# A recurrence in two fp16 halves beside a mixture of experts: the high half is computed four steps ahead, and the f32 state is written to PSUM

## The diff under test

The high half of step n + 4 is made in step n. Its products with `Wh_hi` use the same weight loads as the low half's products of step n: `hi` and `lo` become parts of one tile, and one matmul takes four columns, two of the low half and two of the high half, into the columns of step n and of step n + 4. The products of the high half with `Wh_lo` are made for two steps at once. Pre-activations lie in two banks in place of three, and the f32 tanh writes its result into the third. ScalarE makes the f32 tanh first, then the high one; one semaphore counts both halves. `UNITS` goes from 14 to 16, counted without the two small products of each step.

```diff
-UNITS, FIRST_UNITS, FIRST_STEPS = 14, 24, 6
+UNITS, FIRST_UNITS, FIRST_STEPS = 16, 24, 6
+LEAD = 4
...
-        hi = sb("hi", [P, 2, 2, P], F16)
-        lo = sb("lo", [P, 2, 2, P], F16)
-        h32 = sb("h32", [P, 8], F32)
+        halves = sb("halves", [P, 2, 2, 2, P], F16)
+        lo = halves[:, :, 0]
+        hi = halves[:, :, 1]
+        half_cols = halves[:].rearrange("p i h k (t b) -> p (i h k t) b", b=B)
...
-        xw = bank[0:3]
+        xw = bank[0:2]
+        h32 = bank[2][:, 0:4 * B]
...
-            def hi_products(n):
-
-                blk, tt = divmod(n - 1, STEPS)
-                pe.wait_ge(s_hi, n - FIRST + 1)
-                for w in (wh_hi, wh_lo):
-                    for m in range(2):
-                        for k in range(2):
-                            mm = pe.matmul(preact(n)[:, B * m:B * m + B], w[:, k, m * P:(m + 1) * P],
-                                           hi[:, blk % 2, k, B * tt:B * tt + B], start=False, stop=False,
-                                           skip_group_check=True)
+            def chain_products(n):
+
+                ahead = n + LEAD < N
+                for k in range(2):
+                    mv, mv_order = pair_cols(at_half(0, k, n - 1), at_half(1, k, n + LEAD - 1))
+                    for m in range(2):
+                        dst, dst_order = bank_pair(n, m)
+                        w = wh_hi[:, k, m * P:(m + 1) * P]
+                        if ahead and mv_order == dst_order:
+                            mm = pe.matmul(dst, w, mv, start=False, stop=False, skip_group_check=True)
+                            continue
...
+            def small_products(n, m, k):
+
+                w = wh_lo[:, k, m * P:(m + 1) * P]
+                cols = xw[bank_of(n)][:, column(n):column(n) + 4 * B]
+                dst = cols.rearrange("p (t c b) -> p t c b", c=2, b=B)[:, :, m, :]
+                if n % STEPS:
+                    at = at_half(1, k, n - 1)
+                    pe.matmul(dst, w, half_cols[:, at:at + 2, :], start=False, stop=False, skip_group_check=True)
+                    return 1
...
+            def next_small(n, seeding):
+
+                if n // 2 * 2 + 2 >= N:
+                    return 0
...
+                m = n % 2
+                return sum(small_products(n // 2 * 2 + 2, m, k) for k in range(2)) - 2
...
-                if n + 1 < N:
-                    hi_products(n + 1)
-                else:
-                    pe.wait_ge(s_hi, T + 1)
-                pe.wait_ge(s_lo, n - FIRST + 1)
-                for m in range(2):
-                    for k in range(2):
-                        mm = pe.matmul(preact(n)[:, B * m:B * m + B], wh_hi[:, k, m * P:(m + 1) * P],
-                                       lo[:, pi, k, B * pt:B * pt + B], start=False, stop=False, skip_group_check=True)
-                mm.then_inc(s_pre, 1)
-                units = 0
+                pe.wait_ge(s_half, halves_before(n))
+                chain_products(n).then_inc(s_pre, 1)
...
+                units = next_small(n, seeding)
...
-                if n + 1 < N:
-                    hi_of(n + 1)
                 act.wait_ge(s_pre, n - FIRST + 1)
                 act.activation(h32[:, 4 * (tt % 2):4 * (tt % 2) + 4], preact(n), ACT.Tanh,
                                scale=1 / SCALE).then_inc(s_h32, 1)
+                if n + LEAD < N:
+                    hi_of(n + LEAD)
...
                 v.tensor_tensor(lo[:, i, :, B * tt:B * tt + B],
                                 h32[:, 4 * (tt % 2):4 * (tt % 2) + 4].rearrange("p (c b) -> p c b", c=2),
-                                hi[:, i, :, B * tt:B * tt + B], ALU.subtract).then_inc(s_lo, 1)
+                                hi[:, i, :, B * tt:B * tt + B], ALU.subtract).then_inc(s_half, 1)
```

More of the change, by code:

```diff
@@ L78, in build @@
     BIG = 1.0e6
-    SEEDS = -(-STEPS // 3) * 2 * B
+    SEEDS = STEPS // 2 * 2 * B
     assert KC == 2 and B == 2 and HC * R * 2 == 512 and (N - START) % PERIOD == 0 and START - FIRST > 2 * NCH
@@ L82, in build @@
     assert FIRST * B == R and N - (NBLK - 1) * STEPS == FIRST
+    assert LEAD == 4 and STEPS % 8 == 0 and SEEDS == P
     rows_dram = nc.dram_tensor("expert_rows", (E * REGION, ROWP), F32, kind="Internal").ap()
@@ L272, in build @@
         s_pre = sem("preact")
-        s_hi = sem("h_hi")
         s_h32 = sem("h_full")
-        s_lo = sem("h_lo")
+        s_half = sem("h_hi_and_h_lo")
         s_lg = sem("logits")
@@ L312, in preact, with bank_of, column, halves_before @@
         def preact(n):
+            c = column(n)
+            return xw[bank_of(n)][:, c:c + 2 * B]
+        def bank_of(n):
+            return n // 2 % 2
+        def column(n):
             blk, t = divmod(n, STEPS)
-            c = blk % 2 * P + t // 3 * 2 * B
-            return xw[n % 3][:, c:c + 2 * B]
+            return blk % 2 * P + t // 4 * 4 * B + t % 2 * 2 * B
+        def halves_before(n):
+            return 2 + min(n + LEAD - FIRST, T) + n - FIRST
         def fixed(v):
@@ L422, in xw_mm @@
                 w, xpart = ((wx_hi, x_hi), (wx_hi, x_lo), (wx_lo, x_hi))[n % 3]
-                t0 = (r - blk * STEPS) % 3
-                steps = len(range(t0, STEPS, 3))
                 c = blk % 2 * P
-                dst = xw[r][:, c:c + P].rearrange("p (t c b) -> p t c b", c=2, b=B)[:, 0:steps, m, :]
-                mv = xpart[:, k, :].rearrange("p (t b) -> p t b", b=B)[:, t0:STEPS:3, :]
+                dst = xw[r][:, c:c + P].rearrange("p (s t c b) -> p s t c b", t=2, c=2, b=B)[:, :, :, m, :]
+                mv = xpart[:, k, :].rearrange("p (s r t b) -> p s r t b", r=2, t=2, b=B)[:, :, r]
                 return pe.matmul(dst, w[:, k, m * P:(m + 1) * P], mv, start=False, stop=False, skip_group_check=True)
@@ L432, in next_xw @@
                 each = 1 if blk else 2
-                n = tt - x_hi_at(blk) - 2
-                if n == 0:
+                begin = x_hi_at(blk) + 2
+                if tt == begin:
                     pe.wait_ge(s_xlo, blk + 2)
[L436 to L439, removed]
-                        mm.then_inc(s_xw, 1)
-                    return each
@@ L442, in next_xw @@
-                return 0
-            def hi_products(n):
-                blk, tt = divmod(n - 1, STEPS)
-                pe.wait_ge(s_hi, n - FIRST + 1)
-                for w in (wh_hi, wh_lo):
-                    for m in range(2):
-                        for k in range(2):
-                            mm = pe.matmul(preact(n)[:, B * m:B * m + B], w[:, k, m * P:(m + 1) * P],
-                                           hi[:, blk % 2, k, B * tt:B * tt + B], start=False, stop=False,
-                                           skip_group_check=True)
-                mm.then_inc(s_zh, 1)
+                if tt < begin:
+                    return 0
@@ new lines, in next_xw, with pair_cols @@
+                r = 1 - bank_of(tt)
+                done = each * sum(bank_of(u) == bank_of(tt) for u in range(begin, tt))
+                other = each * sum(bank_of(u) != bank_of(tt) for u in range(begin, tt))
+                for k in range(done, min(done + each, 12)):
+                    mm = xw_mm(blk + 1, r, k)
+                    if k == 11 and other >= 12:
+                        mm.then_inc(s_xw, 1)
+                return max(min(each, 12 - done), 0)
+            def pair_cols(at, to):
+                return half_cols[:, min(at, to):max(at, to) + 1:max(at, to) - min(at, to), :], at < to
@@ new lines, in at_half, with bank_pair @@
+            def at_half(h, k, n):
+                blk, t = divmod(n, STEPS)
+                return ((blk % 2 * 2 + h) * 2 + k) * STEPS + t
+            def bank_pair(n, m):
+                at, to = (column(n) // B + m, column(n + LEAD) // B + m)
+                cols = xw[bank_of(n)][:].rearrange("p (c b) -> p c b", b=B)
+                return cols[:, min(at, to):max(at, to) + 1:max(at, to) - min(at, to), :], at < to
+            def chain_products(n):
+                ahead = n + LEAD < N
+                for k in range(2):
+                    mv, mv_order = pair_cols(at_half(0, k, n - 1), at_half(1, k, n + LEAD - 1))
+                    for m in range(2):
+                        dst, dst_order = bank_pair(n, m)
[3 more added lines that the diff above has]
+                            continue
+                        if ahead:
+                            pe.matmul(preact(n + LEAD)[:, B * m:B * m + B], w,
+                                      half_cols[:, at_half(1, k, n + LEAD - 1), :], start=False, stop=False,
+                                      skip_group_check=True)
+                        mm = pe.matmul(preact(n)[:, B * m:B * m + B], w, half_cols[:, at_half(0, k, n - 1), :],
+                                       start=False, stop=False, skip_group_check=True)
+                return mm
@@ new lines, in early_products @@
+            def early_products(n):
+                for k in range(2):
+                    for m in range(2):
```

(76 more changed lines are left out.)

## The program it belongs to

```
xW = einsum('ntd,dh->nth', x, Wx) + b          # x (2, 1024, 256), H = 256
h_t = tanh(xW_t + h_{t-1} @ Wh)                # 1024 steps, batch of 2
logits = h @ gate_w.T                          # 8 experts, the top 2, softmax of the two
out = x + sum over experts of weight * (silu(h @ wg.T) * (h @ wu.T)) @ wd.T
```

## Baseline

| what | value |
| --- | --- |
| time, median of three runs | 834.11 us (833.47 to 836.25) |
| the profiled execution's span | 832.7 us |
| TensorE busy | 778.1 us, 93% |
| ScalarE busy | 527.2 us, 63% |
| VectorE busy | 447.4 us, 54% |
| granted TensorE clock, mean | 0.901 |
| first f32 tanh, first SiLU, last f32 tanh start at | 9.3, 167.5, 757.8 us |
| from 60 to 150 us: TensorE busy, granted clock | 68.33 of 90 us, 0.50 |
| from 170 to 400 us: TensorE busy, granted clock | 229.96 of 230 us, 1.00 |

### Its profile

How to read it: one execution, slowest core, us unless ns; L and a number is a source line. 1 busy time by engine, 2 the same in 40 slices (tenths; PEclk the granted TensorE clock), 3 DMA queues, 4 the chain that set the end, 5 groups by cost and what they waited for, 6 DMA issues and landing times.

```text
span 832.7 us, 49926 instructions
## 1 busy us (share of the span) xinstructions
PE 778.1 (93%) x21094; PEld 750.1 (90%) x21094; DVE 447.4 (54%) x2572; ACT 527.2 (63%) x2839; POOL 139.3 (17%) x134
## 2 busy tenths in 40 slices
PE   8777777799999999999999999999999999999894
PEld 5666666699999999999999999999999999999894
DVE  5776767545454545454554545455554545456552
ACT  5777777656666656666666666666666666665452
POOL 1010000102112110212121120212020121213332
PEclk7555555599999999999999999999999999999998
DMA  5676666501111111111111110112011111112211
GB/s 145 190 205 192 190 194 182 194 10 33 23 31 32 21 32 20 40 23 30 23 37 23 29 30 16 40 20 43 17 33 23 30 33 21 28 18 40 36 30 25
DMA packets 35662, 49.55 MB, mean 60 GB/s; under 512 B 5712, under 2 KB 22096, under 8 KB 35408
## 3 DMA queue, kind: packets, MB, share of 16 engines
q1 hardware_dynamic: 27200, 36.53, 15.5%
q0 software_dynamic: 7968, 9.58, 7.7%
q10 hardware_dynamic: 272, 0.26, 0.1%
HBM read 35.57 MB, written 12.88 MB: 58 GB/s over the span
## 4 chain that ended last, share of the span: by engine, by line
PE 82%; DMA 5%; ACT 5%; DVE 4%; issue 3%; POOL 1%; POOLq 0%; SPq 0%; ACTq 0%
PE bank L535 26%; PE bank L451 19%; PE bank L615 16%; PE bank L557 13%; ACT h L791 3%; DVE lo L1119 3%; PE bank L566 3%; DMA arena<-w_all 3%; PE bank L428 2%; DMA out<-y_sb,place_now 1%; PE bank L514 1%; PE bank L506 1%; DMA expert_rows<-rows,slot 1%; ACT w_hi L776 1%; PE bank L642 1%
## 5 line engine op out<-in xcount | busy, mean ns | idle before, releaser
L1119 DVE TENSOR_TENSOR lo<-h,hi 128x4 f16<-128x4 f32 x1024 | 168.5, 165 | 340.3 <-ACT h L791 326.6
L783 ACT ACTIVATE hi<-bank 128x4 f16<-128x4 f32 x1024 | 177.4, 173 | 222.0 <-PE bank L451 188.4
L615 PE MATMUL bank<-lo,wh_hi 128*128 128x2 f16 x4096 | 258.4, 167 | 29.7 <-DVE lo L1119 26.2
L451 PE MATMUL bank<-hi,wh_hi 128*128 128x2 f16 x4096 | 251.7, 165 | 6.6 <-ACT hi L783 5.6
L451 PE MATMUL bank<-hi,wh_lo 128*128 128x2 f16 x4096 | 245.3, 163 | 0.0
L615 PEld LDWEIGHTS bank<-lo,wh_hi 128*128 128x128 f16 x4096 | 174.6, 98 | 45.8 <-DVE lo L1119 42.3
L451 PEld LDWEIGHTS bank<-hi,wh_hi 128*128 128x128 f16 x4096 | 199.9, 99 | 12.5 <-ACT hi L783 8.5
L791 ACT ACTIVATE h<-bank 128x4 f32<-128x4 f32 x1024 | 178.2, 174 | 33.2 <-PE bank L615 29.6
L451 PEld LDWEIGHTS bank<-hi,wh_lo 128*128 128x128 f16 x4096 | 177.6, 97 | 0.0
L535 PE MATMUL bank<-x_T,w_hi 128*128 128x128 f16 (+1 forms) x1856 | 154.2, 206 | 3.0 <-issue 1.8
L557 PE MATMUL bank<-arena,w_hi 128*128 128x128 f16 (+1 forms) x1600 | 139.7, 208 | 0.5 <-issue 0.5
(11 more groups left out here) (147 smaller groups left out, 1188.5 us busy)
## 6 DMA issues: line engine op xcount, KB each, us to landing
arena<-w_all SPq DMA_DIRECT2D x96, 256.0 KB, 3.0
xrow<-expert_rows SPq DMA_DIRECT2D x82, 66.0 KB
early<-xT SPq DMA_DIRECT2D x17, 128.0 KB
expert_rows<-pad SPq DMA_DIRECT2D x8, 132.0 KB
expert_rows<-rows,slot POOLq DMA_INDIRECT x64
out<-y_sb,place_wide POOLq DMA_INDIRECT x30
out<-y_sb,place_now POOLq DMA_INDIRECT x20, 3.0
arena<-wh_in ACTq DMA_DIRECT2D x1, 256.0 KB, 3.8
```

Source lines behind the costliest of these rows:

```text
L451: mm = pe.matmul(preact(n)[:, B * m:B * m + B], w[:, k, m * P:(m + 1) * P], hi[:, blk % 2, k, B * tt:B * tt + B], start=False, stop=False, ...
L615: mm = pe.matmul(preact(n)[:, B * m:B * m + B], wh_hi[:, k, m * P:(m + 1) * P], lo[:, pi, k, B * pt:B * pt + B], start=False, stop=False, ...
L783: act.activation(hi[:, blk % 2, :, B * tt:B * tt + B], src, ACT.Tanh, scale=1 / SCALE).then_inc(s_hi, 1)
L1119: v.tensor_tensor(lo[:, i, :, B * tt:B * tt + B], h32[:, 4 * (tt % 2):4 * (tt % 2) + 4].rearrange("p (c b) -> p c b", c=2), hi[:, i, :, B ...
```

## Forecast, written ahead of the run

The prediction took recurrence and TensorE as near-equal limits, with the recurrence alone binding afterwards. Gains of 31 us with tiles and 11 us in early steps gave 834 - 42 = 792 us, stated as 793, range 768 to 828.

## Measured

Run time went down by 2.6%.

| what | before | after |
| --- | --- | --- |
| time, median of four runs each | 834.57 us (833.47 to 836.25) | 814.52 us (813.25 to 815.61) |
| ratio, 95% interval | | 0.9744 (0.9718 to 0.9770) |
| span of the profiled execution | 832.7 us | 812.5 us |
| granted TensorE clock, mean | 0.901 | 0.898 |

The change takes off 20 us, 2.6%. The sign was forecast and the time lies in the range, but the gain is half of the 42 us that the prediction's sum gave.

What follows compares the result with a forecast made beforehand.

Steps and rivals of the forecast that it cites:

- recurrence and TensorE lie almost on top of each other: Step loop before the change: recurrence 0.71 us and TensorE 0.72 us, two limits almost equal.
- the prediction's sum of 0.72 us for TensorE: TensorE per step before: high-half products 0.18 us, low-half 0.12, tile products 0.36, x slice and filler about 0.03 each.
- the recurrence alone binds afterwards: Step after the change: TensorE's share falls to about 0.64 us, so TensorE waits in every step.
- the size of the loop: Recurrence after the change: f32 tanh to subtraction guessed 0.03 us shorter through PSUM, giving a loop of 0.68 us.
- the term of 31 us for the steps with experts' products: The 816 steps with tiles: each falls from 0.723 to 0.685 us, 31 us in all.
- The early term of 11 us: The 208 steps before the tiles: each falls from 0.755 to 0.70 us, 11 us in all.
- The base of 0.755 us: The 208 steps before the tiles: time of each before the change, about 0.755 us.
- queueing behind eight products: Early steps: waiting behind the eight high-half products also goes, counted within the 11 us there.
- The case of a link that keeps its length: f32 tanh to subtraction: if PSUM does not shorten this link, the time is about 822 us.
- That the subtraction would not suffer from an operand in PSUM: VectorE subtraction: not lengthened, as a small PSUM read takes 157 ns and the subtraction from SBUF 160 to 170.
- The end behind the last step: Stretch after the last step: unchanged, so it adds nothing to the forecast gain.
- The slower rival: Tile stage: idle TensorE's clock falls to 0.50, step 1.0 us, kernel about 1,060 us; chance of slower 0.15.

## Afterwards

### Why the prediction was right in sign and range, and twice too large

The main cause of the gain is one link of the recurrence. A step waits for a loop of products, f32 tanh, subtraction, products. The f32 tanh writes to PSUM instead of SBUF, takes 158 ns instead of 174, and the subtraction starts 0.191 us after it instead of 0.207 (means from 250 to 450 us). Those 16 ns times 1,024 steps are 16.4 us of the 20.1 measured. With that write alone put back to SBUF the changed kernel took 831.4 us, 0.9906 of the kernel before where the whole change gave 0.9744, and its median step in the steps with experts' products went back from 0.70 to 0.72 us. The Trainium skill's page "ScalarE: Activation LUTs", section "Step-by-step: what each stage is for", calls PSUM the lower-latency port of the two for a ScalarE result. The trace agrees: 158 against 174 ns for the same four elements.

The link does not give all of that by itself. The kernel before with nothing but the state in PSUM took 827.4 us, where the kernel before took 836.6 and all of the change 817.1 on the same chip. Up to the last four pairs of tiles the link gave most of the gain: step 961, the first of them, started at 688.5 us in the kernel before (profiled on another chip), at 677.0 with the link alone and at 674.6 with all of the change. In the last four pairs, whose products have 64 columns, the kernel with the link alone took 0.777 us a step, longer than the 0.737 of the kernel before, and the changed kernel 0.706. So the larger part of what the rest of the change adds to the link, 6.6 of 11.0 us between these two profiled executions, falls in 95 steps, where TensorE stopped without a named cause in the one kernel and not in the other.

TensorE's time matters in the other steps too. When the changed kernel got up to four filler units more in each step, it took 827.5 us; the mean of steps 252 to 960 rose from 0.706 to 0.718 us, and the first shared product started 0.243 us after the subtraction in place of 0.221.

Point by point:

- The reading that recurrence and TensorE lie almost on top of each other held, but the prediction's sum of 0.72 us for TensorE does not show it: its pieces stand end to end in the chain of waits, so they add up to the step whatever sets it, and a short wait is inside them. The starts of the weight loads show the wait. From 170 to 700 us the first low-half load of a step started 49 ns after the load ahead of it on average, 72 ns without the filler and 36 ns with the state in PSUM alone, while the low-half loads behind it stand 24 ns apart. So the recurrence set the step of the kernel before, by some 25 ns (an estimate from these means); the loads overlap, so the profile shows only 0.8 us of idle time before the low-half loads of this whole stretch. Relief of TensorE alone, the changed kernel with its state in SBUF, left the median step at 0.72 us, the short link alone, the kernel before with its state in PSUM, brought 66% of the steps from 252 on down to 0.705 us or less, both together 95%.
- The step that the recurrence alone binds afterwards held for most steps: without any filler the median step stays at 0.70 us, and from 170 to 700 us 83.6 us of idle time stand before the loads of the changed kernel's shared products.
- The step that failed is the size of the loop. The prediction guessed, with no row behind it, a link shorter by 0.03 us and a loop of 0.68 (0.685 in its sum, which gives 792 us where the last line has 793); that the link shortened at all was a guess that came true. It shortened by 0.016. The two other links of the loop moved by amounts that cancel: from the products to the tanh 0.286 became 0.293 us, from the subtraction to the products 0.228 became 0.221. The loop is 0.704 us by these means, after 0.722. So the term of 31 us for the steps with experts' products measured 15.
- The early term of 11 us, for the 208 steps before the experts' products, measured 5.3, and 3.3 in the second profiled execution of the changed kernel. Both of its ends were off. The base of 0.755 us was too long: the mean of these steps was 0.745. Where 0.755 comes from is not said; the stretch from the first f32 tanh to the first SiLU gives 0.753 over the 210 steps in it, but its last two, of 1.58 us each at a granted clock of 0.50, belong to the next stage. The target of 0.70 was too short: these steps took 0.720 and 0.729. What was booked as queueing behind eight products was mostly not there: relief alone moved these steps by 0.003 us, and the link alone took them to 0.728.
- The case of a link that keeps its length, forecast at about 822 us, was too hopeful as well: with the state back in SBUF the kernel took 0.9906 of the kernel before, some 827 us where that takes 834.6.
- That the subtraction would not suffer from an operand in PSUM held: 163 ns, after 165.
- The end behind the last step, forecast as unchanged, went from 74.9 to 74.2 us.
- The slower rival, a clock that falls to 0.50 in the steps with experts' products, did not come: the granted clock from 170 to 700 us is 1.00. The changed kernel without filler kept it except for short dips and took 821.6 us, some 3 us more than with filler by the ratios, whose intervals overlap. Two of four executions of the kernel before without its filler ran at mean granted clocks of 0.700 and 0.539 and took 955.6 and 1,077.2 us; why the clock fell in these two is not shown.

How much relief alone is worth stays open between 3 us, by the spans of two profiled executions on different chips, and 8 us, by the times on one chip.

### What to carry to other kernels

In a serial loop of small instructions, add up the links from start to start and ask of each which memory it writes: here a four-element tanh handed on through PSUM saved 16 ns a turn, while work taken off TensorE alone left the typical step as it was. The pieces of a chain of waits add up to the step by construction, so they don't tell how much time an engine has left; the start-to-start times of its instructions do. Where a second engine is almost as long as the loop, cut both: in the measured times either alone gave less than half of the gain here. A term per step is better taken from the median interval within a stage than from the stage's length divided by its steps, since a few long steps at the border (0.95 to 1.6 us here) spoil the quotient.

### What the runs showed of the hardware that was not expected

In the last four pairs the products have 64 columns and each step has twice as many of them. In the kernel before with nothing but the state in PSUM, TensorE ran 2,404 products, each with a weight load, in the 74 us from 676 to 750. Fifteen of the steps there took 0.87 to 1.43 us, and in eight of them TensorE stood still for 0.1 to 0.57 us without a named releaser. Two readings fit together. The instruction queue moved about one 16 KB packet in each 3.9 us of that stretch:

```profile
q8 instruction: 19, 0.31, 2.0%
```

Most of these long steps lie five steps apart, about 3.9 us. And each of the eight stops ended 1.0 to 1.8 us before the next of these packets started. So I take the stops for late instruction fetches; that was not tested by a run of its own. The Trainium skill's page "Runtime: NRT & Kernel Launch", section "Instruction fetch mechanics", has the sequencer stream instructions in 16 KiB blocks and calls the crossing of a block mostly hidden. The block's size agrees with the row; if the inference is right, the crossing was not hidden here.

The stops are not tied to the state in PSUM, and the number of products alone doesn't decide them. The kernel before, with 2,529 products in the 75 us from 681 to 756, shows one such stop, of 0.51 us; the same without its filler shows four. The changed kernel, with 1,853 products in 67 us, shows none. What makes the difference between one stop and eight stays open.

TensorE's clock can also be lost to one wait: in the changed kernel without filler, the granted clock fell to 0.50 during a wait of 2.41 us for a pair's rows and stayed there for 6.8 us.

What two more columns in each of the four shared products cost is not isolated. From the first product to the tanh it took 0.286 us with two columns and 0.293 with four, but 0.282 with four where more filler made TensorE late.
